# Earlier transposes and expert look-up, the zero fill on another queue, eight result buffers, and a shorter lead of pass 1

### Which function is being tuned?

```python
def layernorm_attention(x, W, causal):            # 16 heads of 8 columns, float32
    q, k, v = heads(x @ W.q + W.bq), heads(x @ W.k + W.bk), heads(x @ W.v + W.bv)
    s = einsum('bhqd,bhkd->bhqk', q, k) / sqrt(8)  # causal: masked above the diagonal
    return merge(einsum('bhqk,bhkd->bhqd', softmax(s), v)) @ W.o + W.bo

def moe_block(x):                                  # L0_ffn, with attention of its own
    x = x + layernorm_attention(ln(x), L0_ffn, causal=False)
    hn2 = ln(x).reshape(-1, 128)
    idx = argmax(hn2 @ gate_w + gate_b, axis=-1)   # one of 8 experts a row
    y = relu(hn2 @ w1[e] + b1[e]) @ w2[e] + b2[e]  # for each expert e, 128 -> 512 -> 128
    return x + y[idx, arange(rows)]

x = x + 0.5 * moe_block(ln(x))
x = x + layernorm_attention(ln(x), L0_attn, causal=True)
x = x + 0.5 * moe_block(ln(x))
x = x + 0.5 * dense_ffn(ln(x))                     # two low-rank-adapted experts
x = x + layernorm_attention(ln(x), L1_attn, causal=True)
x = x + 0.5 * dense_ffn(ln(x))
```

### What does the change do?

The zero fill of `sorted` moves from the SyncE queue, where its four transfers stood together at 4.0 quads, to ScalarE's queue, one each at 4, 5, 6 and 7 quads. `tt` of a tile stands one tile earlier in the list, ahead of `up` of the tile before. The expert of a tile is read into a register behind the `lay` of the tile before. The result buffers `ysb` are eight instead of four and lie in the space of `pt`, where the second half of the loaded results (`yall`) now shares the place of the sorted rows. Choice and places of the routing are cut into smaller jobs and stand at other times; the eight scatters of the second half stand almost together. Each run of attention begins pass 2 when pass 1 is 1.5 quads ahead, and the lead grows to 2 quads over the next four.

```diff
--- before.py
+++ after.py
@@ -39,7 +39,7 @@
 ROW = P + 1
 NRES = 3
 NWE = 3
-NY = 4
+NY = 8
 FLIPS = 2 + 2 * TOPK
 WE = 2 * F + FB + P
 TWO_ONES = 1.0019378662109375
@@ -73,6 +73,8 @@
 
 LEAD = 2.0
 
+LEAD_IN, LEAD_GROWS = 1.5, 0.125
+
 PREP = [("stats", 7.6), ("rstd", 7.55), ("norm", 7.1), ("hT", 6.9), ("q", 6.7), ("qrem", 6.65), ("k", 6.5),
         ("krem", 6.45), ("qmid", 6.3), ("kmid", 6.1), ("qlo", 6.05), ("klo", 5.9), ("v", 3.0), ("keep", -3.0)]
 
@@ -97,11 +99,11 @@
 LOADS_FIRST, LOADS_FROM, LOADS_EVERY = 8, 3.1, 0.25
 
 
-BESIDE = [("lstats", 0.35), ("lrstd", 0.35), ("xfold", 0.45), ("lnorm", 0.7), ("lT", 0.9), ("gate", 1.1)]
-ALONE = [("lstats", 0.15), ("lrstd", 0.15), ("xfold", 0.2), ("lnorm", 0.5), ("lT", 0.65), ("gate", 0.85)]
-
-ROUTE_BESIDE = [("pick", 1.2), ("rank", 1.35), ("place", 1.4)], 1.8, 0.2
-ROUTE_ALONE = [("pick", 0.9), ("rank", 1.15), ("place", 1.2)], 1.6, 0.16
+BESIDE = [("lstats", 0.35), ("lrstd", 0.35), ("xfold", 0.55), ("lnorm", 0.8), ("lT", 1.3), ("gate", 1.7)]
+ALONE = [("lstats", 0.15), ("lrstd", 0.15), ("xfold", 0.25), ("lnorm", 0.55), ("lT", 0.8), ("gate", 1.05)]
+
+ROUTE_BESIDE = [("pick", 2.0), ("rank", 2.5), ("place", 2.7), ("place", 2.9), ("place", 3.1)], 3.2, 0.15
+ROUTE_ALONE = [("pick", 1.1), ("rank", 1.4), ("place", 1.45), ("place", 1.65), ("place", 1.85)], 1.7, 0.005
 TILE = 0.207
 UNIT = 0.26
 
@@ -111,14 +113,14 @@
     jobs = []
     for t in range(SLOTS):
         up = at + TILE * t
-        jobs += [(up - (0.35 if t < 2 else 2 * TILE - 0.03), "lay", hm, t), (up - (0.3 if t == 0 else 0.05), "tt", hm, t),
+        jobs += [(up - (0.35 if t < 2 else 2 * TILE - 0.03), "lay", hm, t), (up - TILE - 0.05, "tt", hm, t),
                  (up, "up", hm, t), (up + TILE + 0.02, "dn", hm, t), (up + TILE + 0.07, "ysend", hm, t)]
     return jobs
 
 
 def routing(hm, at, how):
     steps, scatter, every = how
-    return [(at + after, name, hm, None) for name, after in steps] + \
+    return [(at + after, name, hm, i - 2 if name == "place" else None) for i, (name, after) in enumerate(steps)] + \
         [(at + scatter + every * j, "scatter", hm, j) for j in range(TILES)]
 
 
@@ -161,13 +163,13 @@
         out.extend(x[1:] for x in sorted(now, key=lambda x: x[0]))
 
     q = -LEAD
-    lead = [(i / 8 - LEAD, i / 8 - LEAD + 1 / 8, None) for i in range(int(8 * LEAD))]
+    lead = [(i / 8 - LEAD_IN, i / 8 - LEAD_IN + 1 / 8, None) for i in range(int(8 * LEAD_IN))]
     body = [(Q + i / nstep[Q], Q + (i + 1) / nstep[Q], (Q, i)) for Q in range(len(quads)) for i in range(nstep[Q])]
     for begin, end, own in lead + body:
         while jobs and jobs[0][0] <= begin:
             out.append(jobs.pop(0)[1:])
         emit_due(slot)
-        to = min(end + LEAD, len(quads))
+        to = min(end + min(LEAD, LEAD_IN + LEAD_GROWS * max(0, end)), len(quads))
         target = sum(nstep[:int(to)]) + (to - int(to)) * (nstep[int(to)] if to < len(quads) else 0)
         while done1 < len(pass1) and done1 + 1 <= target + 1e-6:
             n, g, c, t = pass1[done1]
@@ -207,7 +209,7 @@
     first += [(at, "setup", i, None) for i, at in enumerate(SETUPS)]
     first += [(-200.0 if i < LOADS_FIRST else LOADS_FROM + (i - LOADS_FIRST) * LOADS_EVERY, "load", i, None)
               for i in range(loads)]
-    first += [(-0.9, "wflip", 0, None), (2.9, "gates", 0, None), (4.0, "pads", 0, None), (8.0, "late", 0, None), (8.6, "late", 1, None)]
+    first += [(-0.9, "wflip", 0, None), (2.9, "gates", 0, None), *[(4.0 + hm, "pads", hm, None) for hm in range(4)], (8.0, "late", 0, None), (8.6, "late", 1, None)]
     first += [(14.2 + 0.15 * f, "flip", f, None) for f in range(FLIPS)] + [(15.2, "perm", 0, None)]
     plan = []
     for m, (batches, end) in enumerate((([0, 1, 2, 3], 16), ([4, 5, 6, 7, 8, 9, 10, 11], 32))):
@@ -344,12 +346,13 @@
         we = ptf[:, 0:NWE * WE].rearrange("p (a c) -> p a c", c=WE)
         XS_AT = NWE * WE
         YALL_AT = XS_AT + SLOTS * ROW
+        YSB_AT = YALL_AT + TILES * P
         sorted_rows = [stage[:, 0:SLOTS * ROW].rearrange("p (a c) -> p a c", c=ROW),
                        ptf[:, XS_AT:YALL_AT].rearrange("p (a c) -> p a c", c=ROW)]
-        yall = ptf[:, YALL_AT:YALL_AT + 2 * TILES * P].rearrange("p (a c) -> p a c", c=P)
+        yall = [ptf[:, at:at + TILES * P].rearrange("p (a c) -> p a c", c=P) for at in (YALL_AT, XS_AT)]
+        ysb = ptf[:, YSB_AT:YSB_AT + NY * P].rearrange("p (a c) -> p a c", c=P)
         mid_e = stage[:, 4 * S:6 * S].rearrange("p (a b c) -> p a b c", a=2, c=P)
         hTm = sb("hTm", [P, 2, P])
-        ysb = sb("ysb", [P, NY, P])
 
         relu = stage[:, 0:2 * S].rearrange("p (a c) -> p a c", a=2)
         mid = stage[:, 2 * S:6 * S].rearrange("p (a c) -> p a c", a=FB)
@@ -836,6 +839,10 @@
                     need(a, a_free, at_a[("dn", 2, SLOTS - 1)] + 1)
                     need(a, mid_done, FB * (n - 8) + at - 1)
                     a.activation(relu[:, at % 2, :], b_bank(o), ACT.Relu).then_inc(b_free, 1)
+                elif name == "pads":
+                    need(a, const_done, NCONST)
+                    a.dma_start(d["sorted"][n].rearrange("(t p) c -> p t c", p=P), sorted_rows[0])\
+                        .then_inc(prefilled, 16)
                 elif name == "wflip":
                     a.activation(wT[:, :, :].rearrange("p a c -> p (a c)"), b_bank(o), ACT.Copy).then_inc(b_free, 1)
 
@@ -875,6 +882,12 @@
             def over_e(t):
                 return t[:, :].rearrange("p (i o) -> p i o", o=1).broadcast_to([P, TILES, E])
 
+            def expert_of(eng, hm, t):
+
+                k_ = SLOTS * (hm % 2) + t
+                return eng.value_load(owner[0:1, k_:k_ + 1], min_val=0, max_val=E - 1)
+
+            next_expert = {}
             for ev in plan:
                 name, n, at = ev
                 if name in ATTENTION:
@@ -1027,8 +1041,7 @@
                 elif name == "rank":
                     v.tensor_copy(ranks[:, :, :].rearrange("p i e -> p (i e)"),
                                   pair_of(ka)[:, 0, 0:(TILES + 1) * E]).then_inc(a_free, 1)
-                elif name == "place":
-                    v.wait_ge(picked, n + 1)
+                elif name == "place" and at == 0:
                     v.wait_ge(a_free, at_a[("rank", n, None)] + 1)
                     step(v.scalar_tensor_tensor(more[:, :, :], ranks[:, TILES:TILES + 1, :].rearrange("p o e -> p e o")
                                                 .broadcast_to([P, E, TILES]), 1.0 / P,
@@ -1038,6 +1051,8 @@
                     step(v.tensor_tensor(more[:, :, 0:E], lower_e[:, :, :],
                                          ntile[:, :].rearrange("p (o e) -> p o e", o=1).broadcast_to([P, E, E]), ALU.mult))
                     step(v.tensor_reduce(first[:, :], more[:, :, 0:E], AX, ALU.add))
+                elif name == "place" and at == 1:
+                    v.wait_ge(picked, n + 1)
                     step(v.scalar_tensor_tensor(score[:, :, :], first[:, :].rearrange("p (o e) -> p o e", o=1)
                                                 .broadcast_to([P, TILES, E]), float(P), ranks[:, 0:TILES, :],
                                                 ALU.mult, ALU.add))
@@ -1047,6 +1062,8 @@
                         for b in (0, 1):
                             need(v, rows_sorted[2 * (n % 2) + b], 16 * TB)
                     v.tensor_copy(pos[:, n % 2, :], posf[:, :]).then_inc(placed, 1)
+                elif name == "place":
+                    need(v, placed, n + 1)
                     step(v.tensor_tensor(last_e[:, :], first[:, :], ntile[:, :], ALU.add))
                     v.tensor_tensor(owner_c[:, :, :], count[0:1, :].rearrange("p (t o) -> p t o", o=1)
                                     .broadcast_to([1, SLOTS, E - 1]),
@@ -1056,17 +1073,17 @@
                     v.tensor_reduce(ownerf[:, :], owner_c[:, :, :], AX, ALU.add).then_inc(owner_step, 1)
                     v.wait_ge(owner_step, 3 * n + 2)
                     v.tensor_copy(owner[:, SLOTS * (n % 2):SLOTS * (n % 2 + 1)], ownerf[:, :]).then_inc(owner_step, 1)
-                    need(v, placed, n + 1)
+                    v.wait_ge(owner_step, 3 * n + 3)
+                    next_expert[n] = expert_of(v, n, 0)
                 elif name == "lay":
-                    v.wait_ge(owner_step, 3 * n + 3)
                     need(v, w_rest, 16 * len(rest))
                     need(v, pv_done, at_pv[final_pv(last_batch(n), 3)] + 1)
                     if tile_before(n, at, NWE):
                         need(v, a_free, at_a[("dn", *tile_before(n, at, NWE))] + 1)
-                    k_ = SLOTS * (n % 2) + at
-                    e = v.value_load(owner[0:1, k_:k_ + 1], min_val=0, max_val=E - 1)
-                    v.tensor_copy(we[:, number_of(n, at) % NWE, :], experts[:, bass.ds(e, 1), :]
+                    v.tensor_copy(we[:, number_of(n, at) % NWE, :], experts[:, bass.ds(next_expert[n], 1), :]
                                   .rearrange("p o c -> p (o c)")).then_inc(laid, 1)
```

(16 more changed lines are left out.)

### Where does the old version spend its time?

The page is one execution under the profiler, slowest core; times in us unless marked ns, Lnnn a source line. Parts: engine busy times, 40 slices in busy tenths (PEclk is TensorE's granted clock), DMA queues, the critical chain, the costliest instruction groups (busy, mean ns, idle before and its releaser), DMA issues.

```text
span 1141.0 us, 25462 instructions
## 1 busy us (share of the span) xinstructions
PE 941.0 (82%) x10040; PEld 495.8 (43%) x10040; DVE 790.1 (69%) x1424; ACT 678.7 (59%) x1471; POOL 332.6 (29%) x603
## 2 busy tenths in 40 slices
PE   2699698997757699999998989877577779989997
PEld 1123233234646455554323333266564455555454
DVE  4789498853534677878998989444345578888645
ACT  2288586766425377777798867854252227766731
POOL 3543211421434322323233215235231122211100
PEclk9699898989979999999999999998698899999999
DMA  6118341001022221221120100101200212110000
GB/s 189 38 39 143 69 129 31 21 2 40 32 76 72 60 55 38 59 54 35 31 53 25 40 1 21 37 13 36 67 22 26 56 27 62 46 44 4 4 20 18
DMA packets 75384, 52.29 MB, mean 46 GB/s; under 512 B 16546, under 2 KB 72642, under 8 KB 75266
## 3 DMA queue, kind: packets, MB, share of 16 engines
q1 hardware_dynamic: 71444, 43.84, 15.6%
q0 software_dynamic: 2944, 6.05, 1.6%
q10 hardware_dynamic: 878, 0.79, 0.3%
HBM read 13.64 MB, written 11.06 MB: 22 GB/s over the span
## 4 chain that ended last, share of the span: by engine, by line
PE 50%; DVE 17%; issue 14%; ACT 13%; SPq 3%; DMA 2%; POOL 1%; DVEq 0%; another core or an unknown queue 0%; POOLq 0%; ACTq 0%
PE ps L587 13%; PE ps L661 12%; ACT pt L797 7%; DVE negm L957 5%; PE ps L711 5%; PE ps L725 3%; DVE blockm L948 3%; PE ps L617 3%; PE ps L731 2%; PE ps L593 2%; PE ps L717 2%; ACT stage L832 2%; ACT hTm L825 1%; PE ps L621 1%; SPq L1294 1%
## 5 line engine op out<-in xcount | busy, mean ns | idle before, releaser
L797 ACT ACTIVATE pt<-ps 128x512 f32<-128x512 f32 (+1 forms) x896 | 457.5, 566 | 175.7 <-PE ps L587 128.8
L957 DVE TENSOR_REDUCE negm<-ps 128x2 f32<-128x1024 f32 x256 | 301.8, 1219 | 44.4 <-PE ps L587 41.5
L661 PE MATMUL ps<-pt,va 128*32 128x256 f32 (+1 forms) x4352 | 279.4, 346 | 13.1 <-ACT ot L803 5.2
L948 DVE TENSOR_REDUCE blockm<-ps 128x8 f32<-128x1024 f32 (+1 forms) x192 | 195.5, 1042 | 42.4 <-PE ps L587 28.3
L587 PE MATMUL ps<-ks,qs 61*128 61x128 bf16 (+2 forms) x1536 | 174.4, 294 | 38.4 <-DVE negm L957 15.4
L587 PE MATMUL ps<-qs,ks 64*128 64x128 bf16 (+3 forms) x1408 | 170.6, 299 | 19.2 <-DMA qs<-mrow 9.7
L661 PEld LDWEIGHTS ps<-pt,va 128*32 128x32 f32 x4352 | 92.7, 109 | 127.8 <-issue 82.0
L587 PEld LDWEIGHTS ps<-ks,qs 61*128 61x128 bf16 x1536 | 54.6, 95 | 194.3 <-issue 93.7
L832 ACT ACTIVATE stage<-ps,pt 128x128 f32<-128x128 f32 x240 | 68.6, 368 | 85.1 <-PE ps L711 75.6
L711 PE MATMUL ps<-hTm,pt 128*128 128x128 f32 x480 | 76.6, 308 | 45.4 <-ACT hTm L825 35.1
L1235 POOL CAST mpart<-negm 128x16 bf16<-128x16 f32 x64 | 13.0, 204 | 289.5 <-DVE negm L957 127.2
(11 more groups left out here) (167 smaller groups left out, 1052.3 us busy)
## 6 DMA issues: line engine op xcount, KB each, us to landing
qs<-parts SPq DMA_DIRECT2D x80, 128.0 KB
ks<-parts SPq DMA_DIRECT2D x75, 128.0 KB
experts<-in_L_ffn_w SPq DMA_DIRECT2D x16, 256.0 KB
sorted<-stage SPq DMA_DIRECT2D x4, 967.5 KB, 15.1
qs<-mrow SPq DMA_DIRECT2D x128, 6.0 KB
pt<-y_rows SPq DMA_DIRECT2D x8, 256.0 KB, 4.2
qs<-parts SPq DMA_DIRECT2D x32, 56.0 KB
ks<-parts SPq DMA_DIRECT2D x30, 56.0 KB
```

The source lines that it names most:

```text
L661: ins = pe.matmul(pv_bank[32 * j:32 * j + 32, q0:q1], va[n % 2][:, kb, value_at(g, j):value_at(g, j) + 32], pt[:, k_, from_:from_ + q1 - q ...
L797: a.activation(pt[:, k_ % NPT, S * s:S * s + width], b_bank(o + s)[:, 0:width], ACT.Exp).then_inc(b_free, 1)
L948: v.tensor_reduce(blockm[:, g % 2, :, t, PLACES[c_]], pair_of(ka)[:, :, 0:width].rearrange("p s (b c) -> p s b c", c=P), AX, ALU.max, nega ...
L957: v.tensor_reduce(negm[:, g % 2, :, t, c_], pair_of(ka), AX, ALU.max, negate=True).then_inc(a_free, 1)
```

### What were the times without the change?

| | before |
|---|---|
| median of 3 runs | 1136.4 us (1130.97 to 1138.13) |
| profiled execution, own time | 1143.07 us |
| its span | 1141.0 us |
| granted TensorE clock, mean | 0.934 of full speed |
| TensorE matmuls busy | 941.0 us (82%) |
| VectorE busy | 790.1 us (69%) |
| ScalarE busy | 678.7 us (59%) |
| GpSimd busy | 332.6 us (29%) |
| first expert stage, TensorE busy / clock in 20 us from 300 | 13.46 us / 0.91 |
| the same from 320 | 10.76 us / 0.58 |
| the same from 360 | 16.02 us / 1.00 |
| attention, TensorE / VectorE busy in 20 us from 80 | 19.24 / 19.13 us |
| the same from 120, TensorE busy / clock | 14.75 us / 0.78 |

### What was expected?

The kernel was taken as bound by TensorE nearly everywhere, but in the two expert stages by a chain in which TensorE waits for others. 25 + 4 + 8 = 37 us off 1136.4 gave 1099 us, range 1080 to 1122.

### Did it help?

Change in run time: -4.7%.

The changed kernel takes 1081.9 us (median of 4 runs, 1080.15 to 1084.74), the kernel before 1136.8 us beside it: a ratio of 0.9532, 95% interval 0.9498 to 0.9566, or 53 us less. The profiled execution took 1084.74 us, its span is 1082.9 us; the span of the kernel before is 1141.0 us, so the two traces differ by 58.1 us, some 5 us more than the ratio gives.

What follows compares the result with a forecast made beforehand.

Steps and rivals of the forecast that it cites:

- Transposes one tile ahead: Expert tiles: TensorE's 35.1 us wait for ScalarE's copy of the transposed tile should go; 25 us of it counted.
- Expert look-up: Expert tiles: the look-up is taken out of VectorE's way; no time of its own was given.
- Sorted rows of the second half: Expert stages, second half: scatters standing together end earlier, shortening a 6.5 us wait; 2 us per stage, 4 in all.
- Zero fill on another queue and spread out: Transfer of maxima behind four large ones, a 9.7 us TensorE wait: another queue and spreading save 8 us.
- ScalarE's stall on the fills: Strongest way to slower: ScalarE stalls issuing fills, run starts and second half's load wait longer; 1142 us, slower chance 0.03.
- Lead of half a quad less: Starts of three attention runs: pass 2 starts 4.9 us sooner, but waiting for the first quad's maxima takes most back; 0.

Runs made afterwards that it cites:

- run 1: Not a follow-up kernel: the first of the kernel's three runs of attention; start to its last exponential 266.9 us before the change, 250.1 after.

### Why the sum came out too small, and which of its steps failed

The time was forecast at 1099 us, a gain of 37 us; the gain was 53 us. The direction held, but the sum was the result of two large misses of opposite sign. That the time still lies in the forecast range of 1080 to 1122 us is luck: with the lead left as it was, the kernel would have taken 1055.1 us.

**The main cause of the gain** is that TensorE, which takes its jobs strictly in list order, waits less for other engines, for the most part in the two expert stages: these went from 117.3 and 114.6 us to 92.7 and 86.3, and of these 52.9 us 37.0 are idle time of TensorE and 15.9 busy time, with the same work. Put back one at a time, and each taken by its ratio to the kernel before on the same chip, the later layer norms, gates and routing cost 36.4 us, the earlier transposes 25.6, the zero fills 9.7 and the expert look-up 9.3, each uncertain by 6 to 8 us. Not all of that is in the expert stages: of the 36.4 us, 19.6 belong to norms and gates, which stand in the runs of attention and in the dense part too. **The shorter lead of pass 1 over pass 2 works against it**: with the lead of two quads and everything else changed the kernel takes 1055.1 us instead of 1081.9, 30.7 us by the ratios. 36.4 + 25.6 + 9.7 + 9.3 - 30.7 = 50.3 us, of a measured 53.2; what is left is within the uncertainty of the terms, and the eight result buffers were not tried alone.

- *Transposes one tile ahead, 25 us.* Right: with the transposes alone put back the kernel took 1113.1 us, 25.6 us by the ratios, and the wait for ScalarE's copy of the tile fell from 35.1 to 2.6 us over the span. That only 25 of the 35 us would be won was put down to attention's jobs in the second half of each stage; no run shows that. And one argument beside it was wrong: it took 2.7 us of TensorE per tile as what is left, from four mean lengths each of up and down, though each has eight records a tile, and they overlap. In the changed kernel a tile follows the one before after 1.90 us where nothing else interferes (up matmuls from 276.28 and from 278.18 us): the eight records of a tile's four up matmuls have a mean of 292 ns, but the down matmuls begin 0.89 us after the first of them.
- *Expert look-up, no time given.* Reading a tile's expert one tile ahead was said to get it out of VectorE's way, and was put at nothing. This term was missed: with the look-up put back the kernel took 1096.2 us, 9.3 us by the ratios. TensorE then waits 21.4 us for the copied weights, not 12.1, and 9.4 us for the sorted rows, not 1.0.
- *Sorted rows of the second half, 4 us.* This step failed. It counted only what the scatters, standing together, would take off TensorE's wait for the sorted rows, and gave the later norms and gates no time. With all times of norms, gates and routing put back the kernel took 1120.7 us, 36.4 us by the ratios. 19.6 us of that come back with the norms and gates alone: their transposes stood in TensorE's list before VectorE had made the norms, and TensorE waited 25.8 us over the span before and 2.7 after. The other 16.8 us are the choice, places and scatters: with everything put back TensorE waits 19.5 us for the sorted rows, in the changed kernel 1.0. Before the change these waits were 12.7 us. The 4 us were a guess of how much of them would go; nearly all went.
- *Zero fill on another queue and spread out, 8 us.* Right: 9.7 us. With the four fills together on SyncE again the kernel took 1095.0 us, and TensorE waits 9.6 us for one transfer of maxima; before the change the four held SyncE's issuing for 12.52 us and the small transfer behind them for 5.07 us more, now each takes ScalarE 0.37 to 0.40 us. By the Trainium skill ("DMA: Bandwidth & Descriptors", section "Issuing engines are not separate DMA queues"), transfers of all issuing engines run on the same 16 DMA engines, and a second issuing engine saves only the time of issuing. The trace agrees in that it was SyncE's issuing that the fills held up; no run parts the other queue from the wider spacing. ScalarE's stall on the fills, the way to a slower time that was feared, did not come.
- *Lead of half a quad less, 0 us.* This step failed: it cost 30.7 us. The mechanism that it named, late maxima, is there; its size was missed. The forecast let the maxima of the first quad, which pass 2 needs from pass 1, come late and take back the 4.9 us by which pass 2 was to start sooner in each run. The 4.9 us hold for the first run's kind of quad alone: the other two begin with causal batches, which have six reductions a quad with a mean of 1042 ns, so half a quad is 3.1 us. In fact there was little to take back: from the first reduction to the first exponential runs 2 and 3 need 15.4 and 13.5 us after the change, 16.1 and 13.9 before; run 1 has its first exponential at 51.7 us, not 54.2. What was missed is that the late maxima return in several quads while the lead grows, 13 waits of up to 2.4 us and 20.1 us in sum, and that TensorE's granted clock falls with them (0.87 against 0.96 in the first 77 us of runs 2 and 3). Sending the maxima earlier in the second to fifth quad of each run, with the lead still short, gave 1071.5 us and so about half of the cost back, 9.6 and 7.0 us of it in runs 2 and 3. The other half lies mostly in run 1 and is open.

### What carries over to other kernels?

On an engine that runs its list in order, look for a job whose input is made late on another engine and move it behind work that is ready: one late transpose or norm stops everything behind it. Moving a job the other way costs too: sent two slots earlier in all quads, the maxima cost 26.7 us. If several changes of order go in together, undo each alone, since here one of them hid 31 us of what the others had won.

### What was not expected of the hardware?

Mean times of matmul records can't be added up: the eight records of a tile's four up matmuls, with a mean of 292 ns over the span, take 0.89 us until the next job begins. Four fills of 967.5 KB right behind each other took SyncE 12.52 us to issue, the shortest 0.45 us and the longest 5.69, and a small transfer behind them another 5.07 us. On ScalarE, 11.7 us or more apart, each took at most 0.40 us; how much of the difference is the spacing and how much the queue, no run shows.
